# Eight rotary turns spread over three engines, and the second tile's latents moved forward

**Trace summary.** One profiled execution on the slowest core, in us unless ns is written; L12 is line 12 of the kernel. 1 busy time (PEld: TensorE's weight loads), 2 busy tenths in 40 slices (PEclk: granted clock), 3 DMA queues, 4 the chain that ended last, 5 costly groups with the idle time before them and its releaser, 6 DMA issues.

```text
span 322.7 us, 4846 instructions; the slowest of 8 cores (316.4 to 322.7 us)
## 1 busy us (share of the span) xinstructions
PE 274.8 (85%) x1617; PEld 206.9 (64%) x1617; DVE 218.1 (68%) x559; ACT 154.7 (48%) x390; POOL 120.8 (37%) x110
## 2 busy tenths in 40 slices
PE   0959998676799999999798898998887989999983
PEld 0857978665778687785565565555556965655462
DVE  0202468999989999999876276876765338943564
ACT  1012352224477575654456336877783313788310
POOL 0000003334474554535412216676765204990001
PEclk9996996987989999999999999999998996999998
DMA  6999997970534593834810004820000496000001
GB/s 172 302 257 274 251 305 248 251 273 1 149 127 145 207 290 80 310 88 160 278 52 0 2 0 117 300 92 0 2 0 0 103 131 64 4 5 0 2 0 65
DMA packets 27428, 41.21 MB, mean 128 GB/s; under 512 B 3621, under 2 KB 14918, under 8 KB 27276
## 3 DMA queue, kind: packets, MB, share of 16 engines
q1 hardware_dynamic: 27404, 40.91, 45.2%
HBM read 37.92 MB, written 0.56 MB: 119 GB/s over the span
## 4 chain that ended last, share of the span: by engine, by line
PE 36%; DVE 35%; ACT 10%; issue 8%; SPq 4%; POOL 3%; DMA 3%; DVEq 0%; ACTq 0%; POOLq 0%
DVE gmax L1580 3%; DVE prob L1422 3%; DMA nib_par<-in_nib_par 3%; DVE ints L1271 3%; DVE Wol L1277 2%; PE PS L785 2%; PE PS L717 2%; PE PS L393 2%; DVE r L1408 2%; DVE r L1406 2%; DVE r L1410 2%; PE PS L456 2%; PE PS L420 2%; ACT prob L1016 2%; DVE acc L1296 2%
## 5 line engine op out<-in xcount | busy, mean ns | idle before, releaser
L1728 POOL TENSOR_TENSOR prob<-prob,rsum 128x512 f32<-128x512 f32 (+1 forms) x16 | 25.6, 1598 | 38.2 <-DVE rsum L1429 38.0
L1016 ACT ACTIVATE prob<-prob,nmax 128x128 f32<-128x128 f32 (+1 forms) x64 | 28.4, 446 | 17.7 <-DVE nmax L1422 17.7
L1719 POOL TENSOR_TENSOR qT<-r 64x512 f32<-64x512 f32 x16 | 20.5, 1279 | 32.9 <-DVE r L1410 32.2
L505 PE MATMUL PS<-kT,qT 128*128 128x128 f32 (+1 forms) x128 | 27.1, 362 | 4.3 <-DVE nmax L1422 4.3
L505 PEld LDWEIGHTS PS<-kT,qT 128*128 128x128 f32 x128 | 21.5, 214 | 12.4 <-issue 10.3
L645 PE MATMUL PS<-x1h,ints 128*128 128x256 f16 x88 | 20.8, 275 | 5.1 <-ACT half L1079 2.5
L1024 ACT ACTIVATE pT<-PS 128x512 f32<-128x512 f32 (+1 forms) x16 | 13.0, 812 | 23.9 <-PE PS L518 23.6
L1580 DVE TENSOR_REDUCE gmax<-PS 128x2 f32<-128x512 f32 x32 | 19.7, 681 | 4.9 <-PE PS L745 4.8
L646 PE MATMUL PS<-x1l,ints 128*128 128x256 f16 x88 | 20.6, 272 | 0.0
L1688 POOL TENSOR_TENSOR rstd<-stat,minus_half 128x1 f32<-128x1 f32 x8 | 4.4, 555 | 40.4 <-DVE stat L1315 40.4
L1761 POOL TENSOR_TENSOR Wdl<-wtmp,Wdh 128x512 fp32r<-128x512 f32 x11 | 14.1, 1281 | 14.2 <-ACT Wdh L1068 14.2
(11 more groups left out here) (208 smaller groups left out, 774.5 us busy)
## 6 DMA issues: line engine op xcount, KB each, us to landing
wt_o<-in_o_w SPq DMA_DIRECT2D x8, 1024.0 KB, 9.5
zrep<-zeros SPq DMA_DIRECT2D x11, 384.0 KB, 7.7
ints<-in_qpack SPq DMA_DIRECT2D x11, 384.0 KB, 9.2
wq_i<-in_wq_i SPq DMA_DIRECT2D x4, 1024.0 KB, 10.9
wt_qn<-in_qnT SPq DMA_DIRECT2D x8, 512.0 KB, 7.0
wt_pe<-in_q_pe_w SPq DMA_DIRECT2D x8, 256.0 KB, 7.2
gsc<-in_gsc SPq DMA_DIRECT2D x1, 1408.0 KB, 10.2
wt_k<-in_wkT SPq DMA_DIRECT2D x8, 128.0 KB, 7.2
```

Source lines behind the costliest of these rows:

```text
L505: m = pe.matmul(bank[:, h, 0:nk], qT[c % 3][:, h, j * P:(j + 1) * P], keys, start=True, stop=True)
L1016: ins = act.activation(p, p, ACT.Exp, bias=nmax[i % 3][:, h:h + 1], scale=-1.0, accum_out=psum_[i % 3][:, h:h + 1])
L1719: pool.tensor_tensor(qT[p % 3][KVR:P, 2 * hp:2 * hp + 2, :], r1[u % 2][KVR:P], r2[u % 2][KVR:P], ALU.add).then_inc(sem("q_pe"), 1)
L1728: pool.tensor_tensor(p, p, rsum[i % 3][:].unsqueeze(2).broadcast_to([P, HC, nk]), ALU.mult).then_inc(sem("prob"), 1)
```

**Old kernel.**

| what | us |
|---|---|
| median of 3 runs | 322.63 |
| profiled execution, its own time | 323.99 |
| its span in the trace (core 4, the slowest; the cores take 316.4 to 322.7) | 322.7 |
| VectorE busy, whole span | 218.1 (68%) |
| TensorE busy, whole span | 274.8 (85%) |
| ScalarE busy, whole span | 154.7 (48%) |
| GpSimd busy, whole span | 120.8 (37%) |
| GpSimd idle ahead of its query addition, L1719, released by VectorE's last sine product, L1410 | 32.2 |

**Task.**

```python
q_lat = rmsnorm(hidden_states @ q_a_w, q_a_norm_w)
q = (q_lat @ q_b_w).reshape(b, s, H, QKD).transpose(0, 2, 1, 3)   # H = 32 heads
q_nope, q_pe = (q[..., :NOPE], q[..., NOPE:])                     # 128 and 64 wide
ckv = hidden_states @ kv_a_w
kv_lat, k_pe = (ckv[..., :KV_RANK], ckv[..., KV_RANK:])           # 64 and 64 wide
# rope_interleaved: [x0 * cos - x1 * sin, x1 * cos + x0 * sin]
q_pe = rope_interleaved(q_pe, pos)
...
idx_scores = einsum('bqn,bnqk->bqk', iw, relu(einsum('bqnd,bkd->bnqk', iq, ik)))
_, topk_idx = jax.lax.top_k(idx_scores, TOPK)                     # TOPK = 128
mask = topk_mask & causal
attn = softmax(where(mask, scores * QKD ** (-0.5), -inf))
out = attn @ v, then @ o_w
```

**Modification.** Of the first eight query units VectorE does the cosine product alone. ScalarE copies the two halves of the rows crosswise from PSUM to `r2`, GpSimd multiplies `r2` by the sine and then subtracts it from `r1`. In the indexer the latents of tile 1 and their transposes move forward on TensorE, ScalarE and VectorE; the second fold of the query weights goes to bank 1 in place of bank 0, and waits for the indexer's last query copy rather than for the first fold to be read. `SWAPPED` turns are followed by the same number of top-k steps as before. In the last attention layer three semaphores on the linear layer's weights become one, with the same order of work; that part and its hunks are left out here.

```diff
--- before.py
+++ after.py
@@ -57,6 +57,7 @@
 X1_SCALE = 1024.0
 
 ORING = 3
+SWAPPED = 8
 QRING = 3
 TABLES = 10 * 16
 HALF = QR - P
@@ -314,7 +315,7 @@
 
 
     def fold_q_bank(c):
-        return SPARE if c >= QRING else MISC
+        return SPARE if c >= QRING else (MISC, 1, MISC)[c]
 
 
     def fold_o_bank(c, p):
@@ -436,13 +437,13 @@
         queries(0, 2)
         latents_T(0)
         head_scores(0, 1)
+        latents(1)
         queries(0, 3)
+        latents_T(1)
         head_scores(0, 2)
-        latents(1)
         head_scores(0, 3)
         tensor_fold_q(0, (sem("iw"), 1))
-        latents_T(1)
-        tensor_fold_q(1, (sem("fold_q"), 1))
+        tensor_fold_q(1, (sem("iqT"), 3))
         index_done(pe)
 
 
...
@@ -986,13 +987,13 @@
         queries(2)
         latents_T(0)
         relus(1)
+        squares(1)
         queries(3)
+        latents_T(1)
         relus(2)
-        squares(1)
+        scalar_fold_pe(0)
         relus(3)
         scalar_fold_q(0)
-        scalar_fold_pe(0)
-        latents_T(1)
         scalar_fold_q(1)
         scalar_fold_pe(1)
         index_done(act)
@@ -1006,6 +1007,14 @@
                 act.wait_ge(sem("scores"), 2 * p - 3)
             act.activation(qT[p % 3][0:KVR, 2 * hp:2 * hp + 2, :],
                            PS[0:KVR, QB + u % 2, :].rearrange("p (h n) -> p h n", h=2), ACT.Copy).then_inc(sem("q_abs"), 1)
+            if u < SWAPPED:
+                if u >= 2:
+                    act.wait_ge(sem("q_pe"), u - 1)
+                act.wait_ge(sem("q_cos"), u + 1)
+                bank = PS[:, QB + u % 2, :].rearrange("p (h n) -> p h n", h=2)
+                even, odd = slice(KVR, KVR + 32), slice(KVR + 32, P)
+                act.activation(r2[u % 2][even], bank[odd], ACT.Copy)
+                act.activation(r2[u % 2][odd], bank[even], ACT.Copy).then_inc(sem("q_turned"), 1)
 
 
         def exps(i):
@@ -1383,14 +1392,13 @@
         weigh(0, 0)
         latents_T(0)
         weigh(0, 1)
+        latents(1)
+        latents_T(1)
         weigh(0, 2)
-        latents(1)
         weigh(0, 3)
         topk_steps(1)
         vector_fold_q(0)
-        topk_steps(1)
-        latents_T(1)
-        topk_steps(6)
+        topk_steps(7)
         vector_fold_q(1)
         index_done(dve)
 
@@ -1403,7 +1411,11 @@
             bank = PS[:, QB + u % 2, :].rearrange("p (h n) -> p h n", h=2)
             cos, sin = (qrope[:, k, :].unsqueeze(1).broadcast_to([P, 2, S]) for k in range(2))
             even, odd = slice(KVR, KVR + 32), slice(KVR + 32, P)
-            dve.tensor_tensor(r1[u % 2][KVR:P], bank[KVR:P], cos[KVR:P], ALU.mult)
+            m = dve.tensor_tensor(r1[u % 2][KVR:P], bank[KVR:P], cos[KVR:P], ALU.mult)
+            if u < SWAPPED:
+                m.then_inc(sem("q_cos"), 1)
+                topk_steps(2)
+                return
             topk_steps(1)
             dve.tensor_tensor(r2[u % 2][even], bank[odd], sin[odd], ALU.mult)
             topk_steps(1)
@@ -1716,8 +1728,12 @@
             i = u - AHEAD_Q
             folded = 2 if u < 2 else 3 if i < 1 else min((i - 1) // 2 + 4, NC)
             pool.wait_ge(sem("fold_pe"), folded)
+            if u < SWAPPED:
+                pool.tensor_tensor(r2[u % 2][KVR:P], r2[u % 2][KVR:P], qrope[KVR:P, 1, :].unsqueeze(1).broadcast_to([ROPE, 2, S]),
+                                   ALU.mult).then_inc(sem("q_sin"), 1)
+                pool.wait_ge(sem("q_sin"), u + 1)
             pool.tensor_tensor(qT[p % 3][KVR:P, 2 * hp:2 * hp + 2, :], r1[u % 2][KVR:P], r2[u % 2][KVR:P],
-                               ALU.add).then_inc(sem("q_pe"), 1)
+                               ALU.subtract if u < SWAPPED else ALU.add).then_inc(sem("q_pe"), 1)
 
 
         def divide(i):
...
```

More of the change, by code:

```diff
@@ L845, in linear @@
             if t == 0:
-                pe.wait_ge(sem("linear_lo"), KT)
+                pe.wait_ge(sem("linear_w"), 3 * KT)
                 pe.wait_ge(sem("gqa_added"), 1)
@@ L1810, in gpsimd_gqa @@
         for k in range(KT):
-            pool.tensor_tensor(Wf[:, k, :], Wf[:, k, :], colnorm[:], ALU.mult).then_inc(sem("Wf"), 1)
+            pool.tensor_tensor(Wf[:, k, :], Wf[:, k, :], colnorm[:], ALU.mult).then_inc(sem("linear_w"), 1)
         for k in range(KT):
-            pool.wait_ge(sem("Wf"), k + 1)
+            pool.wait_ge(sem("linear_w"), k + 1)
             pool.wait_ge(sem("v32"), 1)
-            pool.tensor_copy(Wfh[:, k, :], Wf[:, k, :]).then_inc(sem("linear_hi"), 1)
+            pool.tensor_copy(Wfh[:, k, :], Wf[:, k, :]).then_inc(sem("linear_w"), 1)
         for k in range(KT):
-            pool.wait_ge(sem("linear_hi"), k + 1)
-            pool.tensor_tensor(Wfl[:, k, :], Wf[:, k, :], Wfh[:, k, :].bitcast(F32), ALU.subtract).then_inc(sem("linear_lo"), 1)
+            pool.wait_ge(sem("linear_w"), KT + k + 1)
+            pool.tensor_tensor(Wfl[:, k, :], Wf[:, k, :], Wfh[:, k, :].bitcast(F32), ALU.subtract).then_inc(sem("linear_w"), 1)
         for stage in (2, 3):
```

**Estimate beforehand.** VectorE was taken to bound the kernel between 55 and 85 us. Gains of 5.5 (turns up to the mask), 2 (indexer) and 1 us (later turns), less about 1 for tighter queues, made 7.5 us: 315 us, between 310.5 and 320.5.

**Effect.** Run time went down by 0.9%.

The changed kernel takes 319.87 us, the median of 20 runs, against 322.70 us for the kernel before in the same comparison. The medians differ by 2.8 us, where 7.6 us less had been forecast; the ratio is 0.991 (95% interval 0.9883 to 0.9937). The page of after is of core 2: span 320.3 us, DVE 208.6 us busy (218.1 before), ACT 163.8 (154.7), POOL 130.9 (120.8), PE 268.5 (274.8).

What follows compares the result with a forecast made beforehand.

Steps and rivals of the forecast that it cites:

- the bound ahead of the loop: Between 55 and 85 us VectorE bounds the kernel, busy 28.11 of 30 us, while ScalarE and GpSimd have room.
- the 8.3 us: Up to the mask: two 0.69 us products off VectorE in each of six turns; 5 to 6 us kept after handovers.
- what comes earlier should stay earlier: From 110 to 140 us VectorE and TensorE are busy 29.32 and 29.19 of 30 us, so that stage only shifts.
- a further 1 us from the turns of steps 2 and 3: In the loop after the mask, turns six and seven take 2.8 us off VectorE and give perhaps 1 us more.
- the indexer's term: In the indexer, earlier latents and the second fold's own bank remove TensorE's 2.07 us wait: 1.5 to 2.5 us won.
- the turns up to the mask: Six split turns ahead of the mask, counted in the sum as 5.5 us won.
- the 1 us taken off for tighter queues: Taken from the whole sum of 8.5 us: about 1 us lost to tighter queues.
- the sentence on the other side: In the loop, ScalarE awaiting cosine products and GpSimd's longer turns lose the gain: about 327 us; slower by over 1%: 0.05.

**Why the prediction was wrong.**

**The main cause.** The change gains 2.8 us (322.70 to 319.87 us) and not 7.6, because half of the split turns lie in the attention loop, where ScalarE's queue sets the pace of the changed kernel, not VectorE. A step is counted here from the start of VectorE's row maxima to that of the next. In three of the four steps from 0 to 4 the next step waits for ScalarE's exponentials, its query copy and its copy of folded weights, in that order; the change puts two copies of 0.59 us between the last two. From step 0 to step 4 pass 26.54 us, where before it was 23.01. With those copies alone taken out it was 21.39 us, and the kernel took 316.70 us (323.27 us for the kernel before, run beside it); with the same copies moved behind the weight copy it was 22.95 us; with GpSimd's 1.27 us products taken out in their place it was 26.13 us. The second cause, smaller, is that the indexer's part did not give the 1.5 to 2.5 us counted for it.

**Right: the bound ahead of the loop.** VectorE bound the turns ahead of the loop, and the forecast kept 5 to 6 us of the 8.3 us taken off it up to the mask. The mask came 5.0 us sooner. But that the size fits is in part luck. At step 0 the gain was 5.8 us from four turns alone, 4 x 2 x 0.69 = 5.5 us, with nothing lost in the handovers between three engines; turns 4 and 5, counted in the 8.3 us as well, cost 0.8 us: the way from step 0 to step 1 grew by 1.5 us and that from 1 to 2 shrank by 0.6 us.

**Wrong: "what comes earlier should stay earlier", and a further 1 us from the turns of steps 2 and 3.** This is the step that failed. The argument looked at 110 to 140 us, where VectorE is 98% busy, and at 55 to 85 us, and passed over the steps between. It counted time taken off VectorE as time won in the way from step 2 to step 4; the chain of waits of before had that way going through ScalarE, with VectorE idle for 0.88 us on core 4 until ScalarE's weight copy was there. In place of 1 us more, steps 2 to 4 gave back 2.7 us. Past step 4 what was left did stay: 2.3 us earlier at step 4, and at step 15. Against the forecast sum this step was off by 3.7 us, the indexer's term by about 2 us, and the turns up to the mask by 0.5 us; the 1 us taken off for tighter queues and 0.4 us won behind step 15 make up the rest of the 4.8 us between forecast and result.

The Trainium skill, "Perfetto Trace Analysis", section Optimizing Scalar/DVE Operations, says that offloading to ScalarE may make sense if VectorE is saturated. The trace agrees for the turns ahead of the loop, where VectorE was full (5.8 us won). From step 2 to step 4 VectorE was not full but waiting for ScalarE, and the same move lost 2.7 us.

**A lower clock in the step from 0 to 1.** Before the change VectorE set this step's 5.33 us. In the changed kernel it is 6.81 us, and ScalarE starts the exponentials of step 0 later, 2.1 to 2.3 us behind the start of the maxima where it was 1.0, as it waits 1.8 to 2.0 us for TensorE's fold product. In the 4 us ahead of it TensorE's mean granted clock was 0.59 to 0.67 on all eight cores, part of the time at 1.2 GHz and not 2.4: products follow each other 0.21 us apart in place of 0.12. With the split turns but the indexer's old order, five cores had a clock of 1.00 there and took 5.68 to 5.72 us, and three had 0.62 to 0.68 and took 6.67 to 6.88. Either delay alone nearly fits beside VectorE's 5.33 us: at full clock with the copies the step took 5.7 us, and at the low clock without them 5.40 to 5.52. Together they made 6.8. At full clock the changed kernel would by an estimate still have lost 2.4 of the 3.5 us up to step 4 (5.7 + 6.45 + 6.53 + 6.75 = 25.4, against 23.0). Why the clock was lower is open: on core 0 of both runs TensorE had been idle for 1.3 us just before, and went on at 0.21 us a product in one and at 0.12 in the other.

**Wrong: the sentence on the other side named the right stretch and the wrong waits.** It had ScalarE standing still for VectorE's cosine product ahead of the exponentials, and GpSimd's longer turns setting the pace. ScalarE stood still for 0.1 us ahead of three such copies: it was the copies' own time that counted. GpSimd's products were worth nothing that shows: without them three cores at the same low clock took 6.84 to 6.85 us from step 0 to 1, where the changed kernel takes 6.70 to 6.87, and the steps from 1 to 4 took what they took with them. Late weights were no part of it: in the changed kernel no transfer stands in the chain of waits of any core between 58 and 92 us, and with only the four turns ahead of the loop split, the way from step 0 to step 4 took 23.81 us and not 26.54.

**Wrong: 1.5 to 2.5 us from the indexer.** It was worth nothing that can be measured: alone it gave 324.25 us against 324.69 (ratio 0.9989, 0.9957 to 1.0021, so at most 1.4 us), and without it the split turns gave about the whole gain (0.9915 against 0.991). The 2.07 us wait of TensorE ahead of the second fold did go away, but another came in its place. In the changed kernel VectorE waits 2.09 us on all eight cores for ScalarE's copies of the latents' transposes, ahead of its sum of the head scores. Counted from the indexer's first query copy, and on the cores that waited least (the times from the start of the span differ, as that copy ended 0.96 us later in the execution after the change), the sum ended after 24.55 us before and after 25.84 us in the changed kernel; from there to the first turn passed 6.09 and 5.09 us. Together that is 30.64 us against 30.93. That this exchange is the reason is read from these two traces and was not tested by moving one piece at a time; in the one other trace with the old order, on another chip, the shortest such times were 25.73 and 6.09 us.

**A term missing from the sum.** The mask operation at the end of the top-k steps took 0.29 us before and 1.09 us after, since GpSimd's new sine product ran at that moment; see below. It lies on the chain of waits from step 1 to step 2. With the copies of the turns in the loop taken out it was 0.29 us again, and that step took 5.66 us and not 6.45: the 0.8 us were lost there.

**What to carry to other kernels.**

Ahead of moving work off a busy engine, follow the chain of waits through each step in which the work lies, not only through the stage where that engine is full: here the same two copies won 1.4 us a turn ahead of the loop and lengthened two of the four steps in it by 1.35 us each. What takes the work over has a queue with an order, and new work goes behind the operation that the next step waits for; with the copies moved so, four steps took 22.95 us in place of 26.54. Compare the mean of all cores, counted from a common event: one core's view said 9 us where the kernel had won 5. And where a mean moves by some tenths, look at the cores one by one: the 0.4 us that GpSimd's products seemed to be worth were cores with a higher clock.

**What the runs showed of the hardware.**

VectorE's mask operation (128x256, f32 in, bf16 out) took 0.29 us in the kernel before on all eight cores, and 1.08 to 1.10 us in the changed kernel on all eight. In the changed kernel GpSimd's 1.28 us product had begun 0.34 to 0.35 us ahead of it on every core. The timeline of core 4 shows the two and what follows:

```profile
75.21 1.28 POOL L1732 TENSOR_TENSOR r<-r,qrope 64x512 f32<-64x512 f32 x1 [0.54 <-ACT r L1017]
...
76.57 1.27 POOL L1735 TENSOR_TENSOR qT<-r 64x512 f32<-64x512 f32 x1
```

The mask began at 75.55 us and ended at 76.64, just behind the product's end at 76.49. With the sine products taken out of the turns in the loop, GpSimd's addition fell on the mask on seven cores, which took 1.08 to 1.09 us; on the eighth core, core 2, GpSimd was idle and the mask took 0.29 us. With the copies moved it was GpSimd's subtraction of the folded weights (1.27 us, begun 0.30 to 0.32 us ahead), and the mask took 1.09 to 1.12 us. With only four turns split, GpSimd was idle on all eight and it took 0.29 us. The Trainium skill, "SBUF — State Buffer", section Who interferes with whom, states that VectorE in a two-port mode and GpSimd hold a shared pair of ports by turns, for a whole instruction, and that the later one fully blocks. By that rule the mask would wait for the rest of the product, by an estimate 1.28 - 0.34 = 0.94 us. The traces agree roughly, with 0.8 us of added time; and where a product's record ended 0.10 us past the mask's start, with the copies in the loop taken out, nothing was added. That this mask operation runs in a two-port mode is not shown by any trace. The top-k steps beside it, such as a maximum of 0.43 us, took what they took before.

Three engines passing a turn on cost less than was allowed for. In the first turn of core 4, VectorE's cosine product begins at 52.02 us, the copies at 52.75 and 53.35, GpSimd's product at 54.19 and its addition at 55.56, so the sine product starts 0.25 us after the second copy ends, and the other operations follow within 0.1 us.
